# A Flamingo stack of four gated layers: V, GpSimd's clearing and the choice of experts rearranged

### Which function is being tuned?

```python
# third attention, 16 heads of 16 (the fourth is the same without mask and group_prob)
q = _split_heads(query @ wq_k + wq_b, H)
k = _split_heads(key_in @ wk_k + wk_b, H)
v = _split_heads(value @ wv_k + wv_b, H)
logits = jnp.einsum('bhqd,bhkd->bhqk', q, k) / jnp.sqrt(jnp.asarray(dh, q.dtype))
logits = logits + neg[:, None, :, :]
attn = jax.nn.softmax(logits, axis=-1)
attn = attn * group_prob[:, None, :, :]
out = jnp.einsum('bhqk,bhkd->bhqd', attn, v)
...
# third network, 8 experts, 2 for each token
logits = x @ wg.T
logits = SOFTCAP * jnp.tanh(logits / SOFTCAP)
probs = jax.nn.softmax(logits, axis=-1)
topk_vals, topk_ids = jax.lax.top_k(probs, TOP_K)
topk_w = topk_vals / jnp.sum(topk_vals, axis=-1, keepdims=True)
...
```

### What was edited?

In both 16-head attentions V's second half is computed behind the first two scores, and VectorE copies V's halves between and behind the first two maxima. GpSimd clears only the columns of V that stay zero, the first buffer early and the second behind the low part of the next context. In the masked attention the low part of Wk is made behind that of the queries. In the routing the logits are computed with the expert weights as the stationary operand, padded to 32 columns, four strips of 224 tokens one under the other; the capped logits are turned back by 8 transposes and the two best experts are picked from them directly. The softmax is dropped: the weights are 1/(1+e) and e/(1+e) with e the exponential of the difference of the two best, made after the list of tokens. At the end of the experts, four gathered batch elements are added ahead and not two.

```diff
+            def clear_spare(u):
+                flat = v[u].rearrange("k c h w -> k (c h w)").rearrange("k (g w) -> k g w", w=4 * W)
+                pool.memset(flat[:, :, W:3 * W], 0.0).then_inc(cleared, 1)
...
-            for z in v:
-                pool.memset(z, 0.0).then_inc(cleared, 1)
+            clear_spare(0)
...
             low_context(1)
+            clear_spare(1)
...
-                piece(p, first_bank[j])
-            pe.wait_ge(cleared, 11)
-            pe.wait_ge(evened, 4)
-            pe.wait_ge(w_low["k"], 1)
+                if p != ("V", 1, 0):
+                    piece(p, first_bank[j])
             norm.wait(pe)
             scores(0)
             scores(1)
+            pe.wait_ge(even_moved, 1)
+            pe.wait_ge(odd_moved, 1)
+            piece(first[5], first_bank[5])
+            pe.wait_ge(cleared, 10)
+            pe.wait_ge(evened, 4)
+            pe.wait_ge(w_low["k"], 1)
...
-            if norm.powered:
-                low_weights("k")
             for j in range(2, 4):
                 evacuate(first[j], first_bank[j])
             low_queries(dve, 0)
-            dve.wait_ge(cleared, 3)
+            if norm.powered:
+                low_weights("k")
+            maximum(0)
+            dve.wait_ge(cleared, 2)
             evacuate(first[4], first_bank[4])
+            maximum(1)
             evacuate(first[5], first_bank[5])
-            maximum(0)
...
-        for b in range(B):
-            for k in range(DC):
-                mm = pe.matmul(self.psL[:, b, :], self.xT[:, k, b * T:(b + 1) * T], self.wg[:, k, :],
-                               start=(k == 0), stop=(k == DC - 1))
+        for k in range(DC):
+            for q in range(4):
+                mm = pe.matmul(self.psL[STRIP * q:STRIP * q + STRIP, :], self.wg[:, k, :],
+                               self.xT[:, k, R // 4 * q:R // 4 * (q + 1)], start=(k == 0), stop=(k == DC - 1))
         mm.then_inc(self.s_l_ready, 1)
+
+    def tensor_capped(self, pe):
+        pe.wait_ge(self.s_strips_done, 1)
+        for h in range(2):
+            for q in range(4):
+                rows = slice(STRIP * q, STRIP * q + STRIP)
+                mm = pe.transpose(self.turned[0:T, q, STRIP * h:STRIP * h + STRIP], self.strips[rows, h * T:h * T + T],
+                                  self.st["ident"][rows, rows])
+        mm.then_inc(self.s_capped_done, 1)
...
-        act.activation(self.capped, self.psL, ACT.Tanh, scale=1.0 / CAP).then_inc(self.s_capped_done, 1)
+        act.activation(self.strips, self.psL, ACT.Tanh, scale=1.0 / CAP).then_inc(self.s_strips_done, 1)
         act.wait_ge(self.s_shifted_done, 1)
-        act.activation(self.e, self.shifted, ACT.Exp, scale=CAP).then_inc(self.s_e_done, 1)
+        act.activation(self.top, self.apart, ACT.Exp, scale=CAP).then_inc(self.s_exp_done, 1)
...
-        stepped(dve.tensor_reduce(self.max, self.capped, AX, ALU.max))
-        dve.tensor_tensor(self.shifted, self.capped, wide(self.max), ALU.subtract).then_inc(self.s_shifted_done, 1)
-        stepped(dve.tensor_reduce(self.sum, self.e, AX, ALU.add))
-        stepped(dve.reciprocal(self.inv, self.sum))
-        stepped(dve.tensor_tensor(self.p, self.e, wide(self.inv), ALU.mult))
-        for k, (p, eq, w) in enumerate(((self.p, self.eq1, self.w1), (self.p2, self.eq2, self.w2))):
+        for k, (p, eq, w) in enumerate(((self.capped, self.eq1, self.w1), (pairs(self.p2), self.eq2, self.w2))):
...
-                stepped(dve.scalar_tensor_tensor(self.p2, self.one[:, 0], -2.0, self.p, ALU.mult, ALU.add))
+                for h in range(2):
+                    stepped(dve.scalar_tensor_tensor(pairs(self.p2)[:, :, h], pairs(self.one[:, 0])[:, :, h], -4.0,
+                                                     p[:, :, h], ALU.mult, ALU.add))
...
+        dve.wait_ge(self.s_exp_done, 1)
+        stepped(dve.tensor_scalar(self.first[:, 0, :], self.top, 1.0, None, ALU.add))
+        stepped(dve.reciprocal(self.best[:, 0, :], self.first[:, 0, :]))
+        stepped(dve.tensor_tensor(self.best[:, 1, :], self.best[:, 0, :], self.top, ALU.mult))
+        dve.tensor_scalar(self.best, self.best, self.st["tanh_g"][0:T, self.gate:self.gate + 1], None, ALU.mult
+                          ).then_inc(self.s_weighted, 1)
...
+    AHEAD = 4
...
-            gathered(0)
-            gathered(1)
+            for b in range(AHEAD):
+                gathered(b)
             for b in range(B):
-                if b + 2 < B:
-                    gathered(b + 2)
                 returned(b)
+                if b + AHEAD < B:
+                    gathered(b + AHEAD)
```

More of the change, by code:

```diff
@@ L563, in turn @@
                     else:
-                        pe.wait_ge(piece_moved, 4)
+                        pe.wait_ge(piece_moved, 2)
                         pe.wait_ge(odd_moved, 2)
@@ L577, in weigh @@
                     pe.wait_ge(piece_moved, moved(("V", 1, b))[0])
+                if q == 4:
+                    pe.wait_ge(cleared, 11)
                 if e == 0:
@@ L599, in _ @@
                     pe.wait_ge(piece_moved, 1)
-                if p == ("V", 1, 0):
-                    pe.wait_ge(even_moved, 1)
-                    pe.wait_ge(odd_moved, 1)
-                piece(p, first_bank[j])
-            pe.wait_ge(cleared, 11)
-            pe.wait_ge(evened, 4)
-            pe.wait_ge(w_low["k"], 1)
+                if p != ("V", 1, 0):
+                    piece(p, first_bank[j])
             norm.wait(pe)
@@ L719, in _ @@
             low_queries(dve, 0)
-            dve.wait_ge(cleared, 3)
+            if norm.powered:
+                low_weights("k")
+            maximum(0)
+            dve.wait_ge(cleared, 2)
             evacuate(first[4], first_bank[4])
+            maximum(1)
             evacuate(first[5], first_bank[5])
-            maximum(0)
             for n in range(LAST + 1):
-                if n + 1 < PAIRS:
+                if 0 < n < PAIRS - 1:
                     maximum(n + 1)
@@ L1827, with __init__ @@
 CAP = 30.0
+STRIP = 32
 class Assignment:
-    def __init__(self, m, st, xT, wgT, ps, size, blocks, late, gate=6):
+    def __init__(self, m, st, xT, wgT, ps, turned, size, blocks, late, gate=6):
         self.wgT, self.xT, self.st, self.gate = wgT, xT, st, gate
@@ L1854, in place @@
             return view
-        (self.capped, self.shifted, self.e, self.p, self.eq1, self.w1, self.p2, self.eq2, self.w2,
-         self.base) = (place(B, E) for n in range(10))
+        (self.eq1, self.w1, self.p2, self.eq2, self.w2, self.base) = (place(B, E) for n in range(6))
         self.over, self.before_more, self.picked = place(E, self.spans - 1), place(E, E), place(2, B, E)
@@ L1860, in __init__ @@
         assert self.at <= scratch.shape[1]
-        self.wg = m.sb("r_wg", [P, DC, E])
+        self.wg = m.sb("r_wg", [P, DC, STRIP])
+        self.strips = m.sb("r_strips", [P, R // 4])
         self.one = m.sb("r_one", [T, 2, B, E])
@@ L1868, in __init__ @@
         self.sel = m.sb("r_sel", [T, B + 1, E], BF16)
-        self.top, self.itop, self.max, self.sum, self.inv = (m.sb(f"r_{n}", [T, B]) for n in (
-            "top", "itop", "max", "sum", "inv"))
+        self.top, self.apart = m.sb("r_top", [T, B]), m.sb("r_apart", [T, B])
         self.best, self.first = m.sb("r_best", [T, 2, B]), m.sb("r_first", [T, 2, B])
@@ L1883, in __init__ @@
         self.token = m.sb("r_token", [P, size // P, blocks], I32)
-        self.psL = ps[0:T, 0:B * E].rearrange("p (b e) -> p b e", e=E)
+        self.psL = ps[:, 0:R // 4]
+        self.capped = turned[0:T, :, 0:2 * STRIP].rearrange("t q (h e) -> t q h e", h=2)[:, :, :, 0:E]
+        self.turned = turned
         self.psC = ps[0:T, B * E:2 * B * E + E]
@@ L1887, in __init__ @@
         self.psW = ps[:, 384:384 + 3 * late]
-        (self.s_loaded, self.s_consts, self.s_l_ready, self.s_capped_done, self.s_shifted_done, self.s_e_done,
+        (self.s_loaded, self.s_consts, self.s_l_ready, self.s_capped_done, self.s_shifted_done, self.s_strips_done,
          self.s_step, self.s_sel_made, self.s_counted, self.s_expert_made, self.s_hot_made, self.s_listed,
@@ L1891, in __init__ @@
          self.s_slot_weighted) = (m.sem(f"r_{n}") for n in (
-             "loaded", "consts", "l_ready", "capped_done", "shifted_done", "e_done", "step", "sel_made", "counted",
+             "loaded", "consts", "l_ready", "capped_done", "shifted_done", "strips_done", "step", "sel_made", "counted",
              "expert_made", "hot_made", "listed", "token_made", "slot_made", "weighted", "parts_made", "weights_listed",
              "slot_weighted"))
+        self.s_exp_done = m.sem("r_exp_done")
         self.hot = None
     def sync(self, sp):
-        sp.dma_start(self.wg[:], self.wgT.rearrange("(c p) e -> p c e", p=P)).then_inc(self.s_loaded, 16)
+        sp.dma_start(self.wg[:, :, 0:self.E], self.wgT.rearrange("(c p) e -> p c e", p=P)).then_inc(self.s_loaded, 16)
     def gpsimd(self, pool):
@@ L1915, in gpsimd @@
```

(44 more changed lines are left out.)

### Where does the old version spend its time?

How to read it: one execution, slowest core, us unless ns; L and a number is a source line. 1 busy time by engine, 2 the same in 40 slices (tenths; PEclk the granted TensorE clock), 3 DMA queues, 4 the chain that set the end, 5 groups by cost and what they waited for, 6 DMA issues and landing times. The chain is left out here.

```text
span 1295.1 us, 23679 instructions
## 1 busy us (share of the span) xinstructions
PE 1169.7 (90%) x8529; PEld 881.4 (68%) x8529; DVE 814.0 (63%) x1964; ACT 666.3 (51%) x1551; POOL 510.9 (39%) x523
## 2 busy tenths in 40 slices
PE   3999999999999779789999966999999789999776
PEld 3677777777777527556777754888888567777444
DVE  6654555645544334667778746766666667777685
ACT  3344544455454322236667633665665257676565
POOL 1355554456555300037888762000101521550132
PEclk9999999999999879788999966999999879999887
DMA  7000000000000115300010034999995510000000
GB/s 194 1 13 13 2 13 13 1 13 1 1 1 1 32 40 162 116 20 28 24 47 24 12 135 160 377 377 380 350 341 174 181 48 13 25 2 2 2 11 18
DMA packets 81460, 109.03 MB, mean 84 GB/s; under 512 B 9665, under 2 KB 57169, under 8 KB 81345
## 3 DMA queue, kind: packets, MB, share of 16 engines
q1 hardware_dynamic: 79568, 102.93, 24.1%
q0 software_dynamic: 1776, 4.59, 1.2%
HBM read 102.91 MB, written 4.59 MB: 83 GB/s over the span
## 5 line engine op out<-in xcount | busy, mean ns | idle before, releaser
L973 POOL TENSOR_SCALAR a_arena<-a_arena 112x487 f32<-112x487 f32 x128 | 192.6, 1516 | 176.9 <-DVE a_arena L1190 176.9
L1279 ACT ACTIVATE a_arena<-banks,a_arena 112x487 f32<-112x487 f32 x128 | 84.2, 663 | 192.7 <-DVE a_arena L1184 192.7
L1184 DVE TENSOR_REDUCE a_arena<-banks 112x2 f32<-112x974 f32 x64 | 75.0, 1172 | 101.5 <-PE banks L1061 101.5
L567 PE MATMUL banks<-ident,a_arena 112*126 112x112 f32 x768 | 106.4, 276 | 7.5 <-POOL a_arena L445 5.0
L567 PEld LDWEIGHTS banks<-ident,a_arena 112*126 112x126 f32 x768 | 78.0, 145 | 42.3 <-issue 27.5
L2163 DVE TENSOR_TENSOR f_up_low<-f_arena,f_up_high 128x1024 fp32r<-128x1024 f32 x80 | 95.7, 1218 | 9.5 <-ACT f_up_high L2339 9.5
L773 ACT COPY a_arena<-banks 126x336 f32<-126x336 f32 x128 | 56.0, 437 | 70.5 <-PE banks L567 70.5
L2339 ACT CAST f_up_high<-f_arena 128x1024 fp32r<-128x1024 f32 x84 | 84.2, 1056 | 8.9 <-DMA f_arena<-in_L_ffn_w1T 8.3
L2223 POOL DMA_INDIRECT f_arena<-f_rows,f_arena x21 | 20.2, 961 | 171.1 <-PE banks L2261 156.8
L93 PE MATMUL banks<-a_wv_high,a_kvT_high 128*122 128x512 f32 (+1 forms) x212 | 82.0, 387 | 2.1 <-DVE a_kT_low L1136 2.1
L93 PE MATMUL banks<-a_kvT_high,a_wk_high 128*128 128x488 f32 (+1 forms) x184 | 79.2, 431 | 4.2 <-DVE a_wk_low L1152 3.1
(11 more groups left out here) (355 smaller groups left out, 2985.5 us busy)
## 6 DMA issues: line engine op xcount, KB each, us to landing
f_arena<-in_L_ffn_w1T SPq DMA_DIRECT2D x42, 512.0 KB, 8.8
f_arena<-in_L_ffn_w3T SPq DMA_DIRECT2D x42, 512.0 KB, 9.3
a_early<-in_L_ffn_w2T SPq DMA_DIRECT2D x14, 1024.0 KB, 9.9
f_arena<-in_L_ffn_w2T SPq DMA_DIRECT2D x7, 1024.0 KB, 9.0
a_arena<-in_ctx SPq DMA_DIRECT2D x16, 375.0 KB
a_early<-in_ctxT SPq DMA_DIRECT2D x16, 375.0 KB, 4.1
a_arena<-in_ctxT SPq DMA_DIRECT2D x8, 375.0 KB, 11.7
f_y<-f_arena SPq DMA_DIRECT2D x19, 128.0 KB, 8.2
```

Source lines behind the costliest of these rows:

```text
L567: mm = pe.transpose(psT[s][0:SZ, c * T:(c + 1) * T], prob[n % 4 * 2 + s][:, SZ * c:SZ * c + SZ], ident[0:T, 0:T])
L973: pool.tensor_scalar(z, z, inv[:, n % 4, s:s + 1], None, ALU.mult).then_inc(p_ready, 1)
L1184: dve.tensor_reduce(negmax[:, n % 4, :], banks[0:T, 0:2, 0:KEYS], AX, ALU.max, negate=True).then_inc(max_ready, 1)
L1279: act.activation(prob[n % PR][s][:, 0:KEYS], banks[0:T, s, 0:KEYS], ACT.Exp, bias=negmax[:, n % 4, s:s + 1], accum_out=total[:, n % 4, s:s ...
```

### How fast was the old version?

| | |
|---|---|
| median of 3 runs | 1301.17 us (1298.02 to 1305.3) |
| profiled execution | 1296.91 us, its span 1295.1 us, granted clock 0.935 |
| PE busy | 1169.7 us (90%) |
| DVE busy | 814.0 us (63%) |
| ACT busy | 666.3 us (51%) |
| POOL busy | 510.9 us (39%) |

### What was predicted before the run?

The prediction took three short stretches, none limited by throughput, to set the time where the change acts: attentions -2.8 us, routing -2.5, end of the experts +1.1, in sum -4.2 us, hence 1297 us, range 1290 to 1302.

### What happened to the run time?

The kernel now needs 0.5% less time.

Over five runs each the changed kernel took 1294.76 us (1291.43 to 1301.03) and the kernel before 1304.33 us (1298.02 to 1306.01): a ratio of 0.995, interval 0.9925 to 0.9974. In a later series of twelve runs against 35 of before the ratio was 0.9963 (0.9942 to 0.9985). The gain is real and small, and its size is known only roughly: the two intervals reach from 0.15 to 0.75%, and the medians lie 9.6 us apart in the first series and 4.1 us (1296.7 and 1300.83) in the later one.

The account below looks back on a forecast made before the run.

Parts of the forecast that it names:

- The sum: Whole kernel: -2.8 - 2.5 + 1.1 = -4.2 us, hence 1297 us; within 0.5% given 0.64, faster by more 0.31, slower 0.05.
- Routing: Search for the best expert starts some 4.4 us sooner; GpSimd's low weights hold VectorE, so 2.5 us gain counted.
- The gathers ahead: End of the experts: more additions and statistics lie behind VectorE's wait for the last gathered rows, 1.1 us lost.
- the wait that ends last: End of the experts: VectorE's wait for the last gathered rows, until 1019.05, was taken to set the time.
- The attentions: Start of both 16-head attentions: GpSimd's chain sets the first scores; halved clearing and VectorE's V copies give 2.8 us.
- 1.35 were forecast for the last attention: Last attention's start: half of GpSimd's clearing of V is gone, about 1.35 us if it goes by elements.
- 0.7 were for the masked one: Masked attention's start: the queries are made later there, so 0.7 us was taken for the halved clearing.
- The 0.4 us for V's copies behind the first maximum: Both attentions: VectorE's V copies step behind the first maximum, some 0.4 us more gained in each.
- The clock upside: Around the first scores: V's second half fills TensorE's idle time; if the clock stayed high, another 3 to 7 us would go.

### Why the kernel became 0.5% faster, and where the prediction missed

**The cause.** The experts' network is shorter by 3.7 us, and the rest of the change adds nothing that can be measured. From one stage's first instruction to the next's it took 275.05 and 274.89 us in two traces with the old routing where TensorE stopped at the end, as in nine of the ten traces. With the new routing alone it took 272.09 us, and with four gathers added ahead as well 271.02, 270.83, 271.63, 271.55 and 271.21. Of the 3.7 us (274.97 less the five's mean, 271.25), 2.2 us lie ahead of the first gather of rows (it starts 28.7 and 29.0 us after the stage does with the old routing, 26.4 to 27.2 in the five), 0.9 us in the last additions, and 0.6 us between, where the length of TensorE's stop alone differs by more from trace to trace. The new routing and the four gathers ahead, with the old attentions, made the kernel faster by themselves (ratio 0.9977, 0.9959 to 0.9995); the attention part by itself did not (1.0004, 0.9988 to 1.002).

**The sum.** The prediction was 4.2 us less, 1297 us, most likely within 0.5%. The stages give 4.5 us (3.7 in the network and 1.05 in the last attention, less 0.3 lost in the masked one) with the attentions' means over all their traces, and 3.5 us without the one trace in which the masked attention was short. The two series give 0.4 and 0.5% of 1300 us. That the sum came close is luck in part: two of its terms missed in opposite directions.

**Routing, forecast 2.5 us: right in mechanism, slightly too large.** The prediction said that the search would start some 4.4 us sooner and that GpSimd's low weights would take part of it back. The search starts 4.67 us sooner (4.20 us behind the first logit matmul, not 8.87), and the way from there to the choice takes 5.65 us, not 2.83: 2.8 us given back. What was left at the first gather was 2.2 us. That it is contention was shown by holding GpSimd back until the choice was made: the operations of 0.93 and 1.19 us then took 0.23. The Trainium skill, page "SBUF — State Buffer", section "Who interferes with whom", says that a VectorE instruction with two SBUF inputs contends with a GpSimd instruction that reads SBUF; by that rule these are the operations to suffer, and the trace agrees, since the reductions beside them, with one input, stayed at 0.22 us. Holding GpSimd back is no cure: its 10 us then lay across the making of the list, where an operation of 0.17 us took 1.19, so that the way from the choice to the first gather took 16.2 us and not 10.9, and the gather came 3 us later.

**The gathers ahead, forecast 1.1 us lost: the wrong sign; 0.9 us won.** The failed step was the wait that ends last: the prediction took it to be VectorE's wait for the last gathered rows, which the first trace of the old kernel has (0.45 us). It is in that trace alone. In the nine others TensorE stops in the last expert block, for 7.9 to 11.5 us at once or in two parts of 8.4 to 9.5 us together, VectorE waits 10 to 16 us for its last matmuls, and the gathered rows are there. Two more additions fit into that wait and are missing behind it: from the first addition of a matmul's rows to the step with which the next norm goes on it took 9.3 us with four ahead (9.6 with GpSimd's low weights held back), 10.2 with two. No trace has four ahead and no stop, so what the order costs there is not shown.

**The attentions, forecast 2.8 us won: about nothing.** The first half of the reasoning stands: with full clearing put back the first scores returned to exactly 15.74 us after the stage's start, against 14.50, so 1.24 us were won where 1.35 were forecast for the last attention, and 0.6 to 1.25 where 0.7 were for the masked one. The 0.4 us for V's copies behind the first maximum were nothing: where the granted clock is still full, that maximum starts 0.81 to 0.89 us after the first scores in both orders, and the second one starts 0.67 us later than before, behind the copies. What failed is the step from the first scores to the attention's end. In the last attention 1.05 us were left in the mean of the four traces with its new order and nothing put back (189.76 us against 190.81), with single traces from 189.1 to 191.1 against 190.1 to 192.2. In the masked attention they were lost: in three of the four the granted clock falls once more, about 176 us after its start, and costs 3.1 us. In one pair of traces a window there has a clock of 0.80 and 146 matmuls against 0.97 and 178. Over all, the masked attention took 195.4 to 195.8 us in these three and 191.4 in the fourth, 194.5 in the mean, against 194.2 in the mean of four traces of the old one (193.2 to 195.7). Why the clock falls there is open. In all ten traces TensorE stood still for 0.70 us just before that point and its matmul rows leave no other gap in the 12 us ahead of it. With V's second half or GpSimd's clearing put back the fall was there too, so five traces of six with the new attention have it and none of four with the old; in the sixth only GpSimd's work in the network behind was moved.

**The clock upside, forecast as 3 to 7 us if V's second half kept the clock up: under 1 us in the masked attention, not shown in the last one.** In the masked attention the mean granted clock was 0.80 in 17 us around the first pairs in all five traces with V's second half behind the scores, and 0.70 in the one trace with it put back ahead; the way from the first scores to the 21st exponential was 30.2 to 30.5 us and not 30.7. In the last attention the changed kernel kept the clock up longer too (0.70 against 0.55), and with V's second half put back ahead of the scores it was 0.57 and the attention 2.2 us longer. But with the attention part alone, and V behind as well, it was 0.57 too, and a second trace of the old kernel had 0.68. The Trainium skill, page "TensorE: Matmul & The Clock Gate", Part 1, calls the window in which the chip watches activity "free-running", so that the same kernel meets it at another point each run. That fits one kernel with two clocks at one place; no run here shows the window itself.

**The first two profiles** say 1295.1 us before and 1296.5 after, against the measured gain. Before's had the rare network without the stop, 263.21 us for 275.05, and paid part of it elsewhere in unchanged code. The stop isn't the change's: TensorE's is 10.06 us in the second trace of the old kernel and 9.29 in the changed one. In all nine traces the matmuls that end it, or its first part, start 0.63 to 0.64 us behind the start of the ScalarE copy of 0.59 us whose result they read, so it is ScalarE that is late. What ScalarE waits for the profile doesn't show, and the cause stays open.

### What carries over to other kernels?

Before a forecast rests on which wait ends last at a stage's border, look at that border in more than one trace: here the one profile showed, at the very end, a wait for gathered rows that nine others didn't have there, and the term came out with the wrong sign. A few us won at the start of a stage of 190 us only count if they reach its end; time each stage from its first instruction to the next's, since a change of this size drowns in the whole span. And GpSimd's work beside a serial VectorE chain cost time in both places tried: moved behind the first part of the chain, it gave 2.75 us there and cost 5.3 behind it.

### What did the runs show of the hardware that was not expected?

ScalarE stopped in the last expert block of nine of ten traces, for 3.2 and 5.1 us in the changed kernel, waiting for nothing that the profile shows, while GpSimd's gathers went on, and TensorE stood still behind it for 7.9 to 11.5 us in all. The granted clock fell behind a gap of only 0.70 us in one variant of a kernel and not in the other, with the same instructions around it, and the fall cost 3.1 us. And the time of one unchanged kernel varies with its mean clock: the changed kernel took 1291.43 us at 0.944 and 1301.03 us at 0.936, a spread of 9.6 us, larger than the whole gain.
